# Twenty-two filler products taken out of the start, and the steps of every engine put in another order

## What was changed

The functions `fill_values` and `keep_warm` and their 22 calls go. The seven warm-ups move between the first steps of image 0. The lists of TensorE, VectorE, ScalarE, GpSimd and the DMA queue are put in another order, chosen with changes of TensorE's tile shape (the rows and columns that a product occupies) counted. The arithmetic of the steps is unchanged. Of a long diff these are the start of the DMA queue, TensorE's start, its end, and VectorE's list near the end:

```diff
             load_params1()
             load_x(0)
             load_x(1)
-            sp.dma_start(wt[:, N1:N2], params[:, N1:N2]).then_inc(s_w2, 16)
+            load_x(3)
             load_blocks()
-            for i in range(2, B):
-                load_x(i)
+            load_params2()
             load_biases()
+            load_x(2)
...
-            def keep_warm():
-
-
-                mm(psB[:, HB:N][:, 0:QB], ident, wt[:, 0:QB], start=True, stop=True)
-
+            first_means()
             warm_up(0)
+            setup_ln()
             warm_up(1)
+            center(0)
             warm_up(2)
+            pixel_var(0)
             warm_up(3)
             warm_up(4)
+            setup_qkv()
             warm_up(5)
             warm_up(6)
...
             rstd_rows(0)
             setup_bias()
-            keep_warm()
-            keep_warm()
+            group_means(0, 0)
             q_product(0)
             k_product(0)
-            keep_warm()
-            keep_warm()
-            keep_warm()
+            group_means(0, 1)
             v_product(0)
             score_rows(0, 0)
-            fill_values(0)
-            keep_warm()
-            fill_values(0)
             score_rows(0, 1)
+            center(1)
             score_rows(0, 2)
...
             ci2b(2, 0)
             head_scores(3)
+            norms(3)
             ci2b(2, 1)
+            sp_out_a(2)
             ci2b(2, 2)
-            norms(3)
+            k_scaled(3)
             ci2b(2, 3)
             ci2b(2, 4)
-            sp_out_a(2)
+            ci2b(2, 5)
+            t_head(3)
             sp_out_b(2)
-            ci2b(2, 5)
-            k_scaled(3)
-            sp_in_a(3)
-            t_head(3)
             divided_attn(3)
...
+            times_w(3)
+            gelu_product(2, 1)
             conv2(3, 6)
-            gelu_product(2, 0)
-            gelu_product(2, 1)
-            times_w(3)
+            clamp_norms(3)
             conv2(3, 7)
             conv2(3, 8)
-            clamp_norms(3)
+            inverse_norms(3)
             conv2(3, 9)
+            scaled_scores(3)
             conv2(3, 10)
+            softmax_divide(3)
             conv2(3, 11)
+            copy_uw(3)
             conv2(3, 12)
             conv2(3, 13)
-            inverse_norms(3)
+            copy_wmc(3)
             conv2(3, 14)
             conv2(3, 15)
-            scaled_scores(3)
-            softmax_divide(3)
-            copy_uw(3)
-            copy_wmc(3)
```

More of the change, by code:

```diff
@@ L1109, in _ @@
             scores_t(1, 2)
+            pv(1, 1)
             denominator_rows(0)
-            pv(1, 1)
+            scores_t(1, 3)
             pv(1, 2)
+            scores_t(1, 4)
             proj1_a(0)
-            scores_t(1, 3)
+            scores_t(1, 5)
             proj1_b(0)
-            scores_t(1, 4)
+            pv(1, 3)
             proj1_last(0)
-            scores_t(1, 5)
-            pv(1, 3)
+            scores_t(1, 6)
             pv(1, 4)
-            scores_t(1, 6)
+            pv(1, 5)
             group_means(1, 0)
-            pv(1, 5)
             scores_t(1, 7)
+            group_means(0, 2)
             pv(1, 6)
@@ L1148, in _ @@
             k_product(2)
+            v_product(2)
             k_scaled(0)
             sp_in_a(0)
+            score_rows(2, 0)
+            sp_in_b(0)
             t_head(0)
             divided_attn(0)
+            score_rows(2, 1)
+            attn_weights(0)
             t_weights(0)
-            attn_weights(0)
-            v_product(2)
-            score_rows(2, 0)
+            score_rows(2, 2)
+            conv1_a(1)
+            score_rows(2, 3)
+            conv1_b(1)
             t_product(0)
-            conv1_a(1)
-            conv1_b(1)
-            score_rows(2, 1)
+            score_rows(2, 4)
+            conv1_last(1)
+            score_rows(2, 5)
+            transpose_x(1, 0)
             ci1_product(0)
[L1162 to L1166, removed]
             transpose_x(1, 1)
             transpose_x(1, 2)
-            score_rows(2, 4)
-            sp_in_b(0)
-            score_rows(2, 5)
+            score_rows(2, 6)
+            ci2a(0)
+            score_rows(2, 7)
             gram_x(1)
-            score_rows(2, 6)
+            max_rows(2)
+            gram_w(1)
+            scores_t(2, 0)
             ci2b(0, 0)
-            score_rows(2, 7)
-            gram_w(1)
-            max_rows(2)
             ci2b(0, 1)
-            scores_t(2, 0)
             ci2b(0, 2)
-            ci2b(0, 3)
             scores_t(2, 1)
+            head_scores(1)
+            norms(1)
             pv(2, 0)
@@ L1185, in _ @@
             scores_t(2, 2)
+            ci2b(0, 3)
             ci2b(0, 4)
             ci2b(0, 5)
+            ci2b(0, 6)
             scores_t(2, 3)
+            sp_out_a(0)
+            map_mean(0)
+            k_scaled(1)
+            scores_t(2, 4)
+            sp_out_b(0)
             pv(2, 2)
-            scores_t(2, 4)
-            head_scores(1)
+            pv(2, 3)
+            attended_a(0)
+            t_head(1)
+            pv(2, 4)
             scores_t(2, 5)
[L1193 to L1197, removed]
+            attended_b(0)
             scores_t(2, 6)
+            divided_attn(1)
             pv(2, 5)
             scores_t(2, 7)
-            k_scaled(1)
+            t_weights(1)
             pv(2, 6)
             pv(2, 7)
-            map_mean(0)
-            sp_out_b(0)
+            attended_last(0)
             denominators(2)
-            attended_a(0)
-            attended_last(0)
-            t_head(1)
+            attn_weights(1)
             denominator_rows(2)
-            t_weights(1)
-            attended_b(0)
             attended_last_b(0)
-            divided_attn(1)
-            attn_weights(1)
+            group_means(0, 3)
+            proj1_last(2)
             proj1_a(2)
             proj1_b(2)
-            proj1_last(2)
-            group_means(0, 3)
+            center(3)
             proj2_a(0)
+            pixel_var(3)
             proj2_b(0)
             proj2_last(0)
-            center(3)
+            group_means(1, 2)
+            rstd_rows(3)
             sp_in_a(1)
-            pixel_var(3)
+            q_product(3)
+            k_product(3)
+            sp_in_b(1)
             t_product(1)
-            group_means(1, 2)
-            sp_in_b(1)
-            rstd_rows(3)
+            v_product(3)
+            score_rows(3, 0)
+            conv1_a(2)
             ci1_product(1)
-            conv1_a(2)
-            q_product(3)
+            score_rows(3, 1)
             conv1_b(2)
@@ L1236, in _ @@
             transpose_x(2, 0)
-            k_product(3)
+            score_rows(3, 2)
             transpose_x(2, 1)
             transpose_x(2, 2)
-            v_product(3)
+            score_rows(3, 3)
             gram_x(2)
-            score_rows(3, 0)
+            score_rows(3, 4)
             ci2b(1, 0)
             ci2b(1, 1)
-            score_rows(3, 1)
             ci2b(1, 2)
-            score_rows(3, 2)
+            score_rows(3, 5)
             ci2b(1, 3)
             ci2b(1, 4)
-            score_rows(3, 3)
-            gram_w(2)
-            score_rows(3, 4)
             ci2b(1, 5)
             ci2b(1, 6)
-            score_rows(3, 5)
+            score_rows(3, 6)
+            gram_w(2)
+            score_rows(3, 7)
             sp_out_a(1)
-            score_rows(3, 6)
             map_mean(1)
-            sp_out_b(1)
-            score_rows(3, 7)
+            head_scores(2)
+            max_rows(3)
             attended_a(1)
-            max_rows(3)
-            head_scores(2)
-            norms(2)
             scores_t(3, 0)
@@ L1267, in _ @@
             scores_t(3, 1)
-            attended_last(1)
+            norms(2)
             pv(3, 0)
             scores_t(3, 2)
+            sp_out_b(1)
             pv(3, 1)
-            k_scaled(2)
             scores_t(3, 3)
             pv(3, 2)
+            k_scaled(2)
+            scores_t(3, 4)
+            attended_last(1)
             pv(3, 3)
-            scores_t(3, 4)
+            scores_t(3, 5)
             attended_last_b(1)
-            scores_t(3, 5)
             pv(3, 4)
@@ L1793, in _ @@
             setup_zeros()
+            setup_slot1()
             first_stats(0)
             first_stats(1)
+            first_moments()
             setup_ln()
-            first_moments()
+            first_group()
+            setup_marks()
+            first_shift()
+            normed1_half()
             group_matrices()
-            first_group()
+            setup_qkv()
             channel_stats(0, 0, 0)
+            pixel_var(0)
+            channel_stats(0, 1, 0)
             channel_stats(0, 0, 1)
             channel_stats(0, 0, 2)
-            first_shift()
-            normed1_half()
+            setup_weights()
+            channel_stats(0, 1, 1)
             moments(0, 0)
-            channel_stats(0, 1, 0)
-            channel_stats(0, 1, 1)
+            layer_norm(0)
```

(254 more changed lines are left out.)

217 lines of the change are left out of this document (87 added, 130 removed).

## The computation

```python
x = x + block1(gn(x))
x = x + block2(gn(x))

def block1(x):
    xn = layer_norm(x[:, :48]) * ln_w + ln_b
    q, k, v = bn1(w_qkv @ xn)                    # 16, 16, 48 channels
    attn = softmax(q^T k / 4)                    # 1024 x 1024 pixels
    out = v @ attn^T
    return bn2(w_proj @ relu(concat(out, x[:, 48:])))

def block2(x):
    q, k, v = qkv_w @ x                          # 8 heads of 24 channels
    attn = softmax(l2norm(q) @ l2norm(k)^T * temperature)
    at = attn @ v
    conv_x = dw3x3(dw1_w @ v)
    t = cp_in(at)                                # 32 channels
    ci2 = ci2c(dw7x7_dilation3(dw3x3(t)))
    channel_map = cp_out(t * ci1(mean(t)) * ci2)
    x1, x2 = split(dw3x3(sp_in(conv_x)))
    spatial_map = sp_out(gelu(x1) * x2)
    at = (at + channel_map) * sigmoid(spatial_map)
    return proj_w @ (at + conv_x * sigmoid(mean(channel_map))) + proj_b
```

## Where the time went without the edit

| | before |
|---|---|
| median of 3 runs | 343.95 us (343.79 to 353.21) |
| span of the profiled execution | 346.6 us |
| TensorE busy | 314.0 us (91%) |
| VectorE busy | 265.3 us (77%) |
| ScalarE busy | 166.6 us (48%) |
| GpSimd busy | 23.1 us (7%) |
| share of the chain that ended last | TensorE 62%, VectorE 17%, ScalarE 13%, DMA 3% |
| TensorE busy, 120 to 160 us | 37.51 of 40 us |
| TensorE busy, 310 to 346.6 us | 30.05 of 36.6 us |

### One profiled run, no edit

The page is one execution under the profiler, slowest core; times in us unless marked ns, Lnnn a source line. Parts: engine busy times, 40 slices in busy tenths (PEclk is TensorE's granted clock), DMA queues, the critical chain, the costliest instruction groups (busy, mean ns, idle before and its releaser), DMA issues.

```text
span 346.6 us, 6558 instructions
## 1 busy us (share of the span) xinstructions
PE 314.0 (91%) x2736; PEld 151.2 (44%) x2736; DVE 265.3 (77%) x506; ACT 166.6 (48%) x290; POOL 23.1 (7%) x30
## 2 busy tenths in 40 slices
PE   7999997999899999999999899999998779887995
PEld 5555632342447436433543345453343354433431
DVE  6879548745499876897997698869877999769654
ACT  1157055645631496358332587075606781364320
POOL 2320100000003100001000200010000001000000
PEclk9999569999999999999999999999999999999999
DMA  8670000000000013000000430000030130013006
GB/s 213 201 195 8 2 0 0 3 0 2 1 2 0 2 34 73 0 2 0 2 3 0 123 74 2 2 0 2 0 94 0 34 71 2 2 35 71 2 0 182
DMA packets 6090, 12.45 MB, mean 36 GB/s; under 512 B 2094, under 2 KB 2734, under 8 KB 5934
## 3 DMA queue, kind: packets, MB, share of 16 engines
q1 hardware_dynamic: 5548, 11.97, 13.2%
q10 hardware_dynamic: 514, 0.08, 0.2%
HBM read 5.32 MB, written 3.15 MB: 24 GB/s over the span
## 4 chain that ended last, share of the span: by engine, by line
PE 62%; DVE 17%; ACT 13%; issue 3%; DMA 3%; SPq 1%; POOL 0%; ACTq 0%; DVEq 0%; POOLq 0%
PE psB L522 9%; ACT pT L2235 5%; DVE cx L1751 5%; PE psR L522 4%; PE psR L901 4%; PE psO L707 4%; PE psA L522 3%; PE psA L698 3%; PE psO L522 3%; PE psS L522 2%; PE psA L676 2%; DMA up<-up 2%; PE psB L1011 2%; PE psA L901 2%; DVE nmp L1611 2%
## 5 line engine op out<-in xcount | busy, mean ns | idle before, releaser
L1762 DVE SCALAR_TENSOR_TENSOR dd<-spp,wt,dd 112x1024 f32<-112x1024 f32 x32 | 41.1, 1283 | 2.6 <-ACT dd L2348 1.9
L1751 DVE SCALAR_TENSOR_TENSOR cx<-cpA,dw2w,cx 128x1024 f32<-128x1024 f32 x32 | 40.9, 1277 | 0.1
L2235 ACT ACTIVATE pT<-psA 128x1024 f32<-128x1024 f32 x24 | 24.6, 1023 | 19.3 <-PE psA L698 16.8
L707 PE MATMUL psO<-pT,vt 128*64 128x512 f32 x96 | 25.0, 610 | 0.4
L1611 DVE TENSOR_REDUCE nmp<-psA 128x2 f32<-128x1024 f32 x16 | 19.6, 1224 | 7.6 <-PE psA L676 7.4
L1751 DVE SCALAR_TENSOR_TENSOR cx<-cpB,dw2w,cx 128x512 f32<-128x512 f32 x32 | 23.7, 742 | 0.1
L901 PE MATMUL psR<-up,wb 128*32 128x256 f32 (+1 forms) x336 | 21.3, 383 | 0.8 <-DMA up<-up 0.8
L1512 DVE BATCH_NORM_STATS2 st<-x 128x6 f32<-128x512 f32 x24 | 16.0, 686 | 0.2
L698 PE MATMUL psA<-qs,ks 50*128 50x512 f32 x48 | 12.3, 508 | 2.4 <-ACT pT L2235 0.9
L901 PEld LDWEIGHTS psR<-up,wb 128*32 128x32 f32 (+1 forms) x336 | 9.7, 109 | 9.4 <-issue 2.8
L2595 POOL TENSOR_TENSOR gr<-gvar,mhalf 128x2 f32<-128x2 f32 x8 | 5.6, 696 | 117.1 <-DVE gvar L1554 117.1
(11 more groups left out here) (466 smaller groups left out, 699.5 us busy)
## 6 DMA issues: line engine op xcount, KB each, us to landing
up<-up SPq DMA_DIRECT2D x12, 200.0 KB, 3.1
out_dram<-x SPq DMA_DIRECT2D x8, 256.0 KB, 2.2
x<-x_dram SPq DMA_DIRECT2D x3, 512.0 KB, 7.5
wt<-params_dram SPq DMA_DIRECT2D x1, 1151.5 KB, 8.7
tp<-tp SPq DMA_DIRECT2D x8, 136.0 KB, 2.4
x<-x_dram SPq DMA_DIRECT2D x8, 128.0 KB, 5.3
out_dram<-x SPq DMA_DIRECT2D x8, 128.0 KB, 2.4
x<-x_dram SPq DMA_DIRECT2D x1, 320.0 KB, 4.6
```

The costliest lines, as they stand in the source:

```text
L707: last = mm(s.o_ps[rows(n), :], s.vt[:, t, :], s.pT[t % 2][:, n * HB:(n + 1) * HB], start=(t == 0), stop=(t == NKT - 1))
L1751: v.scalar_tensor_tensor(acc, img, dw2w[:, blk, tap:tap + 1], acc, ALU.mult, ALU.add).then_inc(cv_s.of(c), 1)
L1762: v.scalar_tensor_tensor(acc, t.spp[:, dy:dy + HH, dx:dx + WW], par("w_spdw")[:, tap:tap + 1], acc, ALU.mult, ALU.add).then_inc(dv_s.of(c), 1)
L2235: a(s.pT[t % 2][:], s.scoreT_ps[:], ACT.Exp).then_inc(ex_s.of(b), 1)
```

## A guess before measuring

Bound by a serial VectorE-TensorE-ScalarE chain at the start, TensorE from about 52 us, image 3's head attention, copies and 7x7 convolution at the end; 344 - 2.5 + 2.5 - 1 - 3 = 340 us, range 333 to 348.

## Measured

The kernel now needs 4.4% less time.

The changed kernel takes 330.63 us (median of four runs, 329.5 to 335.5) against 346.12 us (median of four runs, 343.8 to 353.2) for the kernel before; the ratio is 0.9561 with an interval of 0.9461 to 0.966.

What follows compares the result with a forecast made beforehand.

Steps and rivals of the forecast that it cites:

- The start is a wash: Start: 22 fillers leaving saves 2.5 us on the chain; image 0's early products at the low clock cost an estimated 2.5.
- In the middle the order trades small gaps, -1 us.: Middle: the new order only trades TensorE's small idle gaps and groups products of one shape, an estimated -1 us.
- Image 3's head path comes earlier, half of 6.2 us, -3 us.: Near the end: norms go ahead of two 7x7 steps, fewer taps before scaled scores; half of 6.2 us counted, -3 us.
- The way to the slower side: the low clock reaches past 50 us.: Without fillers the clock stays 0.50 well past 50 us, plus new waits: 352 us; slower by over 2% given 0.11.

## Afterwards

### Why the prediction was wrong

The main cause of the gain is the order of the steps from about 52 us on, and not the missing fillers. With the old start and all 22 fillers kept, and the new order from image 1's score rows on, the kernel took 329.3 us, as the shortest run of the changed kernel (329.5 us); the new start alone, without fillers and with the old order behind it, made it slower (348.1 us, ratio 1.0113), and the fillers taken out of the old order made it 12 us slower (355.9 us). From image 1's first exponential to the end the profiles have 278.9 us before (193.7 + 43.3 + 41.9) and 265.1 us after (186.5 + 36.5 + 42.1), 13.8 us less, while the spans as a whole differ by 12.9 us. The forecast had counted 4 us for these stages: 1 in the middle and 3 near the end. Both terms were too small, and they are the steps that failed.

- *The start is a wash: 2.5 us of fillers leave the chain, 2.5 us come back by a lower clock.* The sum held in the shortest executions, in part by luck, and its terms are not shown. In the two profiles, image 1's first exponential came at 67.7 us before and 68.6 us after, but the profile of before, from which the prediction read its rows, was itself at the low clock from 35.2 to 48.9 us; the old start with its fillers took 61.9 us where the clock stayed up. The changed kernel's profile shows what the prediction expected, the low level for much of the first 50 us (to 48.5 us), and its start is 6.7 us longer than those 61.9 us. Two other runs of the changed kernel have spans of 327.3 and 327.4 us; with the same 265.1 us behind that step they leave about 62 us for the start, an estimate by subtraction. So the new order of the start can do without the fillers, at best. The price of the low level was put too low: in the old order, leaving the fillers out alone costs 12 us, with the clock at its low level (0.50) from 10.1 us to 54.4 us and once more from 57.8 us to 64.7 us. With the old order behind it the new start took 67.3 us in the profile. The Trainium skill says in "TensorE: Matmul & The Clock Gate", Part 1, that the low level is the default and that activity lifts it; the run without fillers, at 0.50 for 44.3 us on end, agrees in direction, though TensorE was busy for 36.1 us of that stretch.

- *In the middle the order trades small gaps, -1 us.* This is the step that failed most: the stage from image 1's first exponential to image 3's block 1 output took 193.7 us before and 186.5 us after, 7.2 us less. TensorE's idle time there fell by 4.1 us (11.05 to 6.91) and its busy time by 3.1 us. TensorE's share of busy time, 94% (182.65 of 193.7), was read as leaving only small gaps to trade, though 11 us of waiting lay in it. Of these waits, those for row maxima fell from 1.9 to 0.3 us, and those for exponentials from 0.9 us to none, while a new one of 1.6 us for GpSimd came in. What lowered the busy time is open; fewer changes of tile shape give an estimated 0.8 us of it (below). It is no single place: the new order of only the steps between image 2's and image 3's row maxima gave nothing (344.6 us, ratio 0.9993), though image 3's row maxima began 11 us sooner, and the new order from image 2's score rows to the end left the middle at 192.6 us. So most of the middle's gain needs the new order between 52 and 144 us as well (186.5 us with it). The run with 192.6 us had one stretch of 3.4 us at the low clock inside, which can account for at most 1.7 us of the 6.1 us difference. Which steps between 52 and 144 us carry it is open: VectorE waited 7.4 us for the score rows of images 2 and 3 before and 1.0 us after, but with the new order from image 2's score rows on (335.2 and 337.3 us), four spatial taps put into image 2's waits ahead of it brought nothing (337.3 us), as image 2's exponentials then began 4.8 us later, up to 1.7 us of that by the clock.

- *Image 3's head path comes earlier, half of 6.2 us, -3 us.* The direction was right; the size was less than half of what came, and the mechanism was not enough. Image 3's block 1 output to its padding took 43.3 us before and 36.5 us after, 6.8 us less, and the end behind it the same 42 us. But the head path, named as the reason, was not enough: with it alone moved, the softmax division came 5.4 us earlier, the padding half a microsecond, and the kernel took 345.3 us, no less than before. The step left out is what follows the division: image 3's t product, which the padding waits for, stood on TensorE behind the mean of image 2's map, and that behind VectorE's channel product after the last taps. With that mean also moved behind the t product, the stage fell to 39.2 us and the ratio was 0.9906; with the whole new order near the end 38.9 us and 0.9875, a stretch at the low clock included, without which it is an estimated 37.4 us. With the new order from 144 us on it was 36.5 us, so that order ahead of the stage gave the remaining 1 to 2.4 us.

- *The way to the slower side: the low clock reaches past 50 us.* It happens when the fillers leave the old order (low until 64.7 us, 355.9 us), but in the changed kernel's profile the level rose at 48.5 us, 1.5 us short of it. How safe that is, the runs do not show: with the old order behind it, the new start had the low level again from 51.0 to 54.4 us.

- Fewer changes of tile shape explain little. Counting in both traces the weight loads whose rows or columns, rounded up to 32, 64 or 128, differ from those of the load before gives 199 before and 186 after, of which 148 and 142 behind image 1's first exponential. One step of the 7x7 convolution alone took 1.00 us before and four together 3.61 us after, so a change costs some (4 x 1.00 - 3.61) / 3 = 0.13 us, an estimate from these two alone, and six of them 0.8 us. The Trainium skill has in "TensorEngine Tiling (Array Packing)", Key Properties, that a change of the tiling mode drains TensorE; the 0.13 us would fit a small cost of that kind, but no run here separates it from other breaks between the steps.

### What to carry to other kernels

A product that nothing reads can be worth more than the time it takes on the chain: here that held for the old order (12 us) and not, at best, for the new one, so measure the fillers' removal alone as well as together with the new order. When a path on one engine is shortened, look at what stands ahead of its last step on the next engine, for an in-order list makes it wait for another image's work. A stage in which an engine is busy for 94% can still give back its waits, and a piece of a new order says little about the whole: here the steps between image 2's and image 3's row maxima alone gave nothing, and the new order from about 52 us on shortened the middle by 7 us. Before two executions are compared by stage, look where each had the low clock: single stretches of 3.4 us, worth up to 1.7 us, fell into different stages.

### What was not expected of the hardware

Twenty-two products, of which 2.5 us stood on the chain, went with a high clock in the old order: without them it stayed at 0.50 for 44.3 us on end, and the kernel took 12 us more. And the granted clock can read 1.00 over a stretch that ran at the low level: in the changed kernel's profile image 0's key product took 2.01 us at 23 us under a reading of 1.00, against 1.08 us before, since the first change on record came only at 48.5 us. From 6.0 us to that change TensorE was busy for 41.1 of 42.5 us by the profile.
